# Far groups first in the first expert layer, near norms inside its passes, and key tile 0 masked by TensorE

## The chip, the core and the metric

One NeuronCore of a Trainium2 chip runs the whole kernel, in one launch. Its engines are TensorE (PE, with weight loads shown as PEld), VectorE (DVE), ScalarE (ACT), GpSimd (POOL) and SyncE (SP), which issues most DMAs. They run their own instruction streams and wait for each other by semaphores. The metric is the device time in microseconds; lower is better.

## The reference

The input is four images of 64 channels and 56 x 56 pixels, and four texts of 32 tokens with 64 features. A convolutional tokenizer turns an image into 3136 tokens, the text is appended, and 3168 tokens of 64 features then pass four residual blocks:

```python
h = jnp.concatenate([_L0_tok_ref(x, ...), txt], axis=1)
h = h + _L0_attn_ref(_layernorm(h), edge_index, ...)   # 8 heads, masked by edges + diagonal, norm at its end
h = h + _L0_ffn_ref(_layernorm(h), ...)                # 16 experts, top 2, relu, norm at its end
h = h + _L1_attn_ref(_layernorm(h), Wq, Wk, Wv)        # 1 head, see below
h = h + _L1_ffn_ref(_layernorm(h), ...)                # 8 experts, top 2, gelu
```

The edges of the first attention only join tokens below 512. Tokens from 512 on ("far") see themselves alone, so their attended value is their own value; tokens below 512 ("near") need real attention. The second attention has a softmax over queries:

```python
mask = jnp.triu(jnp.ones((n, n), dtype=x.dtype), k=1)
s = (jnp.einsum('bnd,bmd->bnm', q, k) - (1.0 - mask) * 10000000000.0) * scale
s = jax.nn.softmax(s, axis=1)
```

Key m is summed over the queries n < m. Key 0 has no such query, so all its scores are shifted alike and the softmax over them is uniform.

## The kernel before, in words

Tokens lie in tiles of 128 partitions: 25 tiles a batch (TPB), the last with 96 tokens, 100 tiles in all (T). `H` holds the residual stream and `Y` the normed copy that each block works on. The first four tiles of each batch (NEAR_T = 4) are near, the other 21 (FAR_T) far. The program is a row of stages; `stage_end` drains an engine and waits until all five engines have arrived.

**The near stage** (stage 3, `near_*`) is the first attention. Its inputs decide at run time between a near version, which is what runs here, and a general far version, each in its own conditional block (`near_or_far`, L2030). 64 units of two heads each go from scores (TensorE) through maximum (VectorE), exponential (ScalarE) and turning (TensorE) to the output, which VectorE adds to Y (L1757, semaphore `w_added`). Beside them run the far tokens' two layer norms in four rounds: VectorE takes statistics (L1691) and factors, ScalarE the root, GpSimd applies them (L1443 to L1447). Each token needs two norms in a row: norm of Y, times gamma, added to H, and then norm of H into Y, the input of the expert layer. At the end of the stage VectorE does both norms for the 16 near tiles (L1764 to L1780): statistics, moments, root on ScalarE (`deviations`, L1383), factors, and four operations over 128 x 1024 elements in the first norm, two in the second. Then comes `stage_end(e, 3)`.

**The expert layer** (`ffn`, called as f0 with norms=True) works in groups of 8 tiles (SUP), 13 groups (NSUP), the last of 4 tiles. Group s takes E = 16 passes, one an expert; pass n = s * 16 + x. The loops start two groups early (LEAD = 2) for the gating of the first groups: TensorE turns the tiles (`xt_turn`, L916), ScalarE copies, TensorE makes logits (L923), VectorE picks the two best experts (`gate_step`, L1132 to L1179) with an exponential of ScalarE between (L1106), TensorE turns the gates (L929), SyncE stores them and loads them back spread over partitions (L885, L894). In a pass, TensorE makes the hidden product (L940, two hidden banks), ScalarE applies relu (L1091), TensorE makes the output (L952, YB = 3 output banks), VectorE multiplies by the gate (L1238, called the weighted sum here), and GpSimd adds to the group's total (L1266). TensorE works in pairs of passes and two passes ahead: for x = 0, 2, 4, ... it issues hidden n + 2 and n + 3, then output n and n + 1. Hidden n waits for activation n - 2, output n for weighted sum n - 3. ScalarE takes activation n as soon as hidden n is there. Other steps hang behind the pass at which the loops name them (`norms_after` and the like). GpSimd opens the layer with adding the second norm's beta to all of H (L1256), four operations of 25 tiles each.

**The second attention** (`a1_*`) goes over key tiles j of each batch, and for each over up to four spans s of queries (a unit). Scores (L2210) go to one of two pairs of PSUM banks, VectorE takes the maximum over queries (L2384), ScalarE the exponential (L2297), GpSimd scales the values (L2148), and six units later TensorE multiplies them (L2232). Scores of unit u wait for the exponential of unit u - 2. A tile's diagonal part is masked by TensorE, which adds a bf16 matrix through an identity (L2215, L2219). Key tile 0 is different, as key 0 needs another constant (MASK_ALL) than the rest: VectorE adds the mask while it copies the scores from PSUM to SBUF (L2377 to L2381), and the maximum and the exponential read the copy. There are four such units a batch, three of 1024 queries and one of 96.

## Time and profile before

| | |
|---|---|
| median of 3 runs | 1752.67 us (1749.87 to 1753.97) |
| the profiled execution | 1748.35 us |
| its span, first to last instruction | 1746.6 us |
| granted TensorE clock, mean | 0.951 of full |
| TensorE busy | 1513.5 us, 87% of the span |
| VectorE, ScalarE, GpSimd busy | 1198.3, 1025.7, 756.5 us |

The page gives busy times, the span in 40 slices of 43.7 us, the queues, the chain that ended last, and the costliest groups of instructions. The windows view gives the same busy times for stretches that one chooses, the timeline lists instructions in order of time, and the source view gathers all instructions of a line. TensorE's busy time is partly modelled, so it is read together with the gaps and with the granted clock. The stages of this execution: tokenizer until about 260 us, near stage until 521, first expert layer until 981, second attention until 1488, second expert layer until the end.

### The profile page before, as it was taken

How to read it: one execution, taken by the hardware profiler on the slowest of the kernel's cores; microseconds unless marked ns; L12 is line 12 of the kernel's file. 1: busy time of each engine (PE TensorE's matmuls, PEld its weight loads, DVE VectorE, ACT ScalarE, POOL GpSimd, SP SyncE). 2: the span in 40 equal slices, each digit the busy share in tenths (PEclk: the TensorE clock that was granted, in tenths of full speed). 3: DMA queues.
4: the chain of work that ended last, by engine and by line, in shares of the span. 5: the costliest groups of instructions: out<-in, count | busy, mean ns of one | idle time of the engine just before them, and what ended most of it. 6: DMA issues, size and time to landing. Idle time of an engine off the chain costs nothing. (4 is left out here: it accounts for less than half of the span.)

```text
span 1746.6 us, 24722 instructions
## 1 busy us (share of the span) xinstructions
PE 1513.5 (87%) x8256; PEld 667.8 (38%) x8256; DVE 1198.3 (69%) x2539; ACT 1025.7 (59%) x1762; POOL 756.5 (43%) x777
## 2 busy tenths in 40 slices
PE   0999975988846999999999689989999899599998
PEld 0666655544522333333333343323333233233333
DVE  4466678878755677777777455656666666588885
ACT  1444444766723587777777335545555455688875
POOL 2666772656204556656656102111121111355555
PEclk9999988999977999999999789999999999799999
DMA  9544020000004755565555000000000000365665
GB/s 233 105 79 79 2 94 4 1 1 1 1 2 102 155 135 124 123 135 127 131 127 118 1 1 0 1 1 1 1 1 1 1 1 1 80 129 112 142 131 120
DMA packets 92181, 113.65 MB, mean 65 GB/s; under 512 B 42809, under 2 KB 48657, under 8 KB 90769
## 3 DMA queue, kind: packets, MB, share of 16 engines
q1 hardware_dynamic: 84664, 107.14, 28.7%
q10 hardware_dynamic: 3288, 4.80, 0.9%
q8 instruction: 69, 1.13, 0.3%
q0 software_dynamic: 4096, 0.07, 0.2%
q14 instruction: 64, 0.52, 0.1%
HBM read 92.92 MB, written 8.78 MB: 58 GB/s over the span
## 5 line engine op out<-in xcount | busy, mean ns | idle before, releaser
L1266 POOL TENSOR_TENSOR f_total<-f_total,f_term 128x512 f32<-128x512 f32 (+1 forms) x286 | 360.5, 1261 | 289.9 <-DVE f_term L1238 274.7
L1091 ACT ACTIVATE f_hid<-bank,bias 128x1024 f32<-128x1024 f32 (+1 forms) x312 | 326.1, 1075 | 87.1 <-PE bank L940 84.9
L940 PE MATMUL bank<-f_XT,f_w 64*128 64x512 f32 (+1 forms) x1248 | 313.2, 613 | 13.4 <-ACT f_hid L1091 13.3
L2384 DVE TENSOR_REDUCE a_nm<-bank 128x1 f32<-128x1024 f32 (+5 forms) x204 | 206.0, 1023 | 138.9 <-PE bank L2210 76.3
L2297 ACT ACTIVATE a_prb<-bank,a_nm 128x1024 f32<-128x1024 f32 (+5 forms) x204 | 194.5, 954 | 169.6 <-DVE a_nm L2384 168.8
L952 PE MATMUL bank<-f_hid,f_w 128*64 128x512 f32 (+1 forms) x1248 | 291.9, 588 | 0.2 <-DVE f_term L1238 0.2
L1238 DVE SCALAR_TENSOR_TENSOR f_term<-bank,bias,f_wb 128x512 f32<-128x512 f32 (+1 forms) x286 | 205.8, 725 | 109.3 <-PE bank L952 95.6
L2210 PE MATMUL bank<-a_QT,a_KT 64*128 64x512 f32 (+4 forms) x848 | 211.6, 572 | 40.9 <-ACT a_prb L2297 38.8
L2148 POOL TENSOR_SCALAR a_vs<-Y,a_fc,a_tot 128x64 f32<-128x64 f32 x192 | 72.6, 393 | 324.4 <-DVE a_tot L2350 318.2
L2232 PE MATMUL bank<-a_prb,a_vs 128*64 128x512 f32 (+4 forms) x848 | 182.4, 537 | 0.9 <-POOL a_vs L2148 0.9
L940 PEld LDWEIGHTS bank<-f_XT,f_w 64*128 64x128 f32 x1248 | 104.5, 187 | 159.0 <-ACT f_hid L1091 77.9
L526 POOL DMA_INDIRECT edge_cells_dram<-edge_one,edge_cell x128 | 138.4, 1081 | 60.6 <-issue 34.2
L952 PEld LDWEIGHTS bank<-f_hid,f_w 128*64 128x64 f32 x1248 | 75.7, 136 | 196.6 <-issue 159.3
L2210 PEld LDWEIGHTS bank<-a_QT,a_KT 64*128 64x128 f32 x848 | 70.4, 190 | 161.9 <-ACT a_prb L2297 138.6
L690 DVE TENSOR_TENSOR gated<-gate,img_col 128x448 f32<-128x448 f32 x112 | 64.9, 621 | 68.5 <-ACT gate L636 68.5
L1626 ACT ACTIVATE a_prob<-bank,a_nmax 128x512 f32<-128x512 f32 x128 | 81.0, 686 | 44.7 <-DVE a_nmax L1734 43.4
L2232 PEld LDWEIGHTS bank<-a_prb,a_vs 128*64 128x64 f32 x848 | 56.1, 137 | 97.3 <-issue 71.9
L1734 DVE TENSOR_REDUCE a_nmax<-bank 128x2 f32<-128x1024 f32 x64 | 77.9, 1218 | 18.4 <-PE bank L1507 17.8
L1516 PE MATMUL bank<-ident,a_prob 128*128 128x128 f32 x512 | 74.3, 285 | 15.6 <-ACT a_prob L1626 13.4
L636 ACT ACTIVATE gate<-bank,bias 128x448 f32<-128x448 f32 x140 | 76.6, 637 | 5.9 <-PE bank L569 2.4
L1516 PEld LDWEIGHTS bank<-ident,a_prob 128*128 128x128 f32 x512 | 63.4, 148 | 33.4 <-ACT a_prob L1626 18.5
L625 ACT ACTIVATE h<-bank,bias 128x224 f32<-128x224 f32 x28 | 12.5, 447 | 103.1 <-PE bank L558 103.1
(291 smaller groups left out, 2136.1 us busy)
## 6 DMA issues: line engine op xcount, KB each, us to landing
f_wb<-f_gates_dram SPq DMA_DIRECT2D x156, 512.0 KB, 6.8
edge_cells_dram<-blank ACTq DMA_DIRECT2D x4, 1024.0 KB, 10.0
img_row<-img_col SPq DMA_DIRECT2D x4, 841.0 KB, 12.4
img_col<-img_col SPq DMA_DIRECT2D x4, 840.8 KB, 8.9
img_row<-img_col SPq DMA_DIRECT2D x4, 826.5 KB, 15.5
img_col<-in_x_dram SPq DMA_DIRECT2D x4, 784.0 KB, 8.4
edge_cells<-edge_cells_dram SPq DMA_DIRECT2D x3, 1024.0 KB, 8.2
out_dram<-H SPq DMA_DIRECT2D x9, 256.0 KB, 10.2
```

The source lines that it names most:

```text
L526: e.indirect_dma_start(out=cells_dram[w][:, :], out_offset=bass.IndirectOffsetOnAxis(ap=edge_cell[:, j:j + 1], axis=0), in_=edge_one[:, :] ...
L940: mm = e.matmul(hidden_bank[n % 2][:, h, 0:w], w1[h * D:(h + 1) * D, x, :], XT[h * D:(h + 1) * D, s * BANK:s * BANK + w], start=True, stop ...
L952: mm = e.matmul(out_bank[n % YB][h * D:(h + 1) * D, 0:w], w2[:, x, :], hid[n % HR][:, h, 0:w], start=True, stop=True, skip_group_check=True)
L1091: e.activation(hid[n % HR][:, :, 0:w], hidden_bank[n % 2][:, :, 0:w], func, bias=bcol(name + "_b1", x)).then_inc(S["act_done"], 1)
L1238: e.scalar_tensor_tensor(out=dst[:, 0:w], in0=out_bank[n % YB][:, 0:w], scalar=bcol(name + "_b2", x), in1=wb[n // QUAD % WB_SLOTS][:, x % ...
L1266: e.tensor_tensor(total[s % 2][:, 0:w], total[s % 2][:, 0:w], term[k % TR][:, 0:w], ALU.add).then_inc(S["summed"], 1)
L1516: mm = e.transpose(bank[4 + i][:, k * P:(k + 1) * P], prob[(2 * u + i) % PR][:, k * P:(k + 1) * P], ident[:, :])
L1626: e.activation(prob[n % PR][:, :], bank[2 * (u % 2) + i][:, :], ACT.Exp, bias=nmax[:, n:n + 1]).then_inc(G["exp_ready"], 1)
L2210: mm = e.matmul(score_bank(u)[:, h, 0:ws[h]], KT[h * D:(h + 1) * D, t, :], QT[h * D:(h + 1) * D, c:c + ws[h]], start=True, stop=not diag, ...
L2232: mm = e.matmul(bank[4 + s][h * D:(h + 1) * D, 0:ws[h]], vs[u % VR][:, :], prb[u % R][:, h, 0:ws[h]], start=(j == 0), stop=(j == TPB - 1), ...
L2297: e.activation(p, src, ACT.Exp, bias=nm[t % RT][:, s:s + 1], accum_out=sm[t % RT][:, s:s + 1]).then_inc(Z["exp_ready"], 1)
L2384: e.tensor_reduce(nm[t % RT][:, s:s + 1], src, axes, ALU.max, negate=True).then_inc(Z["max_ready"], 1)
```

## The change

- The groups of the first expert layer are taken in another order. Groups 1, 2, 4 and 5, which hold far tiles only, come first, then 0, 3, 6 and the rest in order.
- The near tokens' two norms leave the end of the near stage. They become 14 steps of VectorE behind passes 2, 3, 5 to 9, 12, 13 and 15 to 19 (NEAR_AT = 2 plus the list NEAR_AT_STEPS), with their two roots on ScalarE behind its activations of passes 4 and 14. The first group with near tiles is turned in pass 40 and waits for `near_normed`.
- The barrier between near stage and expert layer is gone (STAGES 6 to 5). In its place TensorE waits for the last output addition, GpSimd for the last scores, and each group's turning waits for `far_normed` of its batch.
- The second norm's beta is added to far rows of H by GpSimd in the near stage, behind each batch's second norm, and to near rows by VectorE as one of the 14 steps.
- Buffers of the near stage are laid out so that the expert layer's don't collide with those still in use. The far version is adapted; it doesn't run here.
- Key tile 0 of the second attention is masked by TensorE: a bf16 matrix for the diagonal square through the identity, and for all other queries a product of one row of key constants with one row of ones. VectorE's maximum and ScalarE's exponential then read PSUM.

The core of the diff, in which the moved functions `far_rows`, `near_rows` and `near_over_d` and the far version's parts are left out:

```diff
@@ near_norm, new
+        NEAR_STEPS = 14
+        def near_norm(e, ch, step):
+            y, h = near_rows(Y), near_rows(H)
+            k, part = divmod(step, NEAR_STEPS // 2)
+            src, m, st = (Y, H)[k], near_mom[k], near_st
+            if part == 0:
+                if k == 0:
+                    e.wait_ge(ln_beta, B)
+                for b in range(B):
+                    for t in range(NEAR_T):
+                        last = e.bn_stats(st[:, b * NEAR_T + t, :], src[:, b * TPB + t, :])
+                ch.link(last)
+            elif part == 1:
...
+                e.tensor_scalar(m[:, 3, :], m[:, 2, :], 1.0 / D, LN_EPS, ALU.mult, ALU.add).then_inc(n_var, 1)
+            elif part == 2:
+                e.wait_ge(n_std, 2 + k + 1)
+                ch.link(e.reciprocal(m[:, 3, :], m[:, 3, :]))
...
+            elif part == 3:
+                ch.link(e.tensor_tensor(y, (y, h)[k], near_over_d(k, 3), ALU.mult))
+            elif part == 4:
+                shifted = e.tensor_tensor(y, y, near_over_d(k, 4), ALU.add)
+                if k == 0:
+                    ch.link(shifted)
+                else:
+                    shifted.then_inc(S["near_normed"], 1)
+            elif part == 5:
+                if k == 0:
+                    ch.link(e.tensor_tensor(y, y, near_over_t(0), ALU.mult))
+                else:
+                    ch.link(e.tensor_tensor(h, h, near_over_t(3), ALU.add))
+            elif k == 0:
+                ch.link(e.tensor_tensor(h, h, y, ALU.add))
+
+        def near_deviation(e, k):
+            v = near_mom[k][:, 3, :]
+            e.wait_ge(n_var, B + k + 1)
+            e.activation(v, v, ACT.Sqrt).then_inc(n_std, 1)
@@ ffn
+        LATE_GROUPS = 4
+            ORDER = list(range(NSUP))
+            if norms:
+                early = [g for g in ORDER[:-1] if all(t % TPB >= NEAR_T for t in range(g * SUP, (g + 1) * SUP))][:LATE_GROUPS]
+                ORDER = early + [g for g in ORDER if g not in early]
+            NEAR_AT = 2
+            NEAR_AT_STEPS = [0, 1, 3, 4, 5, 6, 7, 10, 11, 13, 14, 15, 16, 17]
@@ xt_turn
+                    else:
+                        first, last = ORDER[s] * SUP, ORDER[s] * SUP + 2 * pairs(s) - 1
+                        e.wait_ge(S["far_normed"], last // TPB + 1)
+                        if first % TPB < NEAR_T or last // TPB > first // TPB:
+                            e.wait_ge(S["near_normed"], 1)
@@ c_scalar
                             norms_after(s, x)
+                            if s * E + x - NEAR_AT in (NEAR_AT_STEPS[1] + 1, NEAR_AT_STEPS[8] + 1):
+                                near_deviation(e, (s * E + x - NEAR_AT) // (NEAR_AT_STEPS[8] + 1))
@@ c_vector
                             norms_after(s, x)
+                            if live(s) and s * E + x - NEAR_AT in NEAR_AT_STEPS:
+                                near_norm(e, near_ch, NEAR_AT_STEPS.index(s * E + x - NEAR_AT))
@@ c_gpsimd
-                if norms:
-                    for b in range(B):
-                        e.tensor_tensor(rows_of(H, b), rows_of(H, b), over_t(3), ALU.add).then_inc(S["beta"], 1)
@@ near_gpsimd
+                    else:
+                        shifted.then_inc(S["far_normed"], 1)
+                        e.tensor_tensor(h, h, over_t(3, FAR_T), ALU.add).then_inc(S["beta"], 1)
+            e.wait_ge(G["s_ready"], NU0)
@@ near_tensor
+            e.wait_ge(G["w_added"], B)
@@ near_scalar
-            for k in range(2):
-                deviations(e, near_mom[k], NROUND + k)
@@ near_vector (the whole norm of L1771 to L1780)
-            y, h = near_rows(Y), near_rows(H)
             e.wait_ge(G["w_added"], B)
...
@@ near_or_far
-            stage_end(e, 3)
@@ a1_tensor, scores
                         mm = e.matmul(score_bank(u)[:, h, 0:ws[h]], KT[h * D:(h + 1) * D, t, :], QT[h * D:(h + 1) * D, c:c + ws[h]],
-                                      start=True, stop=not diag, skip_group_check=True)
+                                      start=True, stop=not diag and j > 0, skip_group_check=True)
+                if j == 0:
+                    for h in range(2):
+                        own = P if s == 0 and h == 0 else 0
+                        if own:
+                            e.matmul(score_bank(u)[:, h, 0:own], ident_bf[:, :], later0, start=False, stop=True, skip_group_check=True)
+                        if ws[h]:
+                            mm = e.matmul(score_bank(u)[:, h, own:ws[h]], past_keys, all_queries[:, 0:ws[h] - own],
+                                          start=False, stop=True, skip_group_check=True)
@@ a1_scalar
-                src = p if j == 0 else region(score_bank(u), j, s)
+                src = region(score_bank(u), j, s)
@@ a1_vector
-                if j == 0:
-                    if u >= R:
-                        e.wait_ge(Z["attended"], u - R + 1)
-                    p = region(prb[u % R], j, s)
-                    if s == 0:
-                        masked.mark(e.tensor_tensor(p[:, 0, 0:P], src[:, 0, 0:P], laterf[:, :], ALU.add))
-                        masked.mark(e.tensor_scalar(p[:, 0, P:BANK], src[:, 0, P:BANK], first_key[:, :], None, ALU.add))
-                        masked.link(e.tensor_scalar(p[:, 1, :], src[:, 1, :], first_key[:, :], None, ALU.add))
-                    else:
-                        masked.link(e.tensor_scalar(p, src, first_key[:, :], None, ALU.add))
-                    src = p
```

## Rows read from the trace of the kernel before

A timeline row gives the start in us, the duration of the merged piece in us, the engine, the line, the operation with its tiles, the count, and in brackets how long the engine had been idle and who released it. A windows row gives the length, the busy time of PE, PEld, DVE, ACT and POOL with instruction counts, the granted TensorE clock as a share of full speed, the DMA share and GB/s.

**Rows 1.** Windows view by stage: the gap between attention and expert layer, then the layer itself:

```profile
503.00:545.00 42.00, 6.61 (x27) 5.35 (x29) 28.15 (x74) 3.39 (x7) 14.44 (x6) 0.50 0.03 7
...
545.00:968.00 423.00, 416.68 (x1852) 141.15 (x1852) 312.37 (x611) 310.33 (x494) 248.82 (x195) 0.99 0.59 131
```

**Rows 2.** Timeline of the end of attention, until the barrier lets TensorE start:

```profile
502.44 0.42 DVE L1757 TENSOR_TENSOR Y<-Y,bank 128x256 f32<-128x256 f32 x1 [1.82 <-PE bank L1554]
...
502.90 2.12 DVE L1771 BATCH_NORM_STATS2 near_norm_stats<-Y 128x6 f32<-128x64 f32 x16
...
506.10 0.22 ACT L1383 ACTIVATE near_norm_moments<-near_norm_moments 128x16 f32<-128x16 f32 x1 [3.25 <-DVE near_norm_moments L1372]
...
517.07 1.22 DVE L1777 TENSOR_TENSOR Y<-Y,near_norm_moments 128x1024 f32<-128x1024 f32 x1
...
521.50 1.11 PE L916 MATMUL bank<-ident,Y 128*128 128x128 f32 x4 [19.10 <-DVEq L181]
```

**Rows 3.** Timeline of the barrier behind the first expert layer, for comparison:

```profile
980.53 1.06 ACT L1022 ACTIVATE Y<-Y,f_cs 128x64 f32<-128x64 f32 x4 [0.24 <-DVE f_cs L1005]
...
981.69 1.97 PE L2160 MATMUL bank<-ident,Y 128*128 128x128 f32 x8 [13.92 <-SPq L181]
```

**Rows 4.** Timeline of the expert layer's preamble, up to its first weighted sum:

```profile
521.78 14.19 POOL L1256 TENSOR_TENSOR H<-H,gb 128x1600 f32<-128x1600 f32 x4
...
525.42 0.29 DVE L1143 TENSOR_TENSOR f_LG<-bank,f_gb 128x128 f32<-128x128 f32 x1 [7.13 <-PE bank L923]
...
529.03 3.52 DVE L1134 TENSOR_TENSOR f_oh<-f_oh,f_place 128x128 f32<-128x128 f32 x1
...
538.29 0.21 ACT L1106 ACTIVATE f_red<-f_red 128x8 f32<-128x8 f32 x1 [13.68 <-DVE f_red L1161]
...
544.93 0.29 DVE L1143 TENSOR_TENSOR f_LG<-bank,f_gb 128x128 f32<-128x128 f32 x1 [4.72 <-PE bank L923]
...
549.01 0.21 ACT L1106 ACTIVATE f_red<-f_red 128x8 f32<-128x8 f32 x1 [0.95 <-DVE f_red L1161]
...
552.54 0.75 DVE L1238 SCALAR_TENSOR_TENSOR f_total<-bank,bias,f_wb 128x512 f32<-128x512 f32 x1 [3.56 <-PE bank L952]
```

**Rows 5.** Timeline of passes 2 to 5, then of passes 12 to 17:

```profile
554.38 2.12 ACT L1091 ACTIVATE f_hid<-bank,bias 128x1024 f32<-128x1024 f32 x2 [1.81 <-PE bank L940]
...
556.25 1.61 DVE L1238 SCALAR_TENSOR_TENSOR f_term<-bank,bias,f_wb 128x512 f32<-128x512 f32 x2 [0.80 <-PE bank L952]
...
557.25 1.99 PE L940 MATMUL bank<-f_XT,f_w 64*128 64x512 f32 x8
...
577.77 1.99 PE L940 MATMUL bank<-f_XT,f_w 64*128 64x512 f32 x8
...
580.45 0.17 DVE L1161 TENSOR_TENSOR f_red<-f_red 128x8 f32<-128x8 f32 x1
```

**Rows 6.** Windows view of attention, where TensorE paused for about 2.7 us:

```profile
460.00:464.00 4.00, 1.35 (x10) 0.94 (x8) 2.72 (x5) 3.96 (x6) 1.82 (x1) 1.00 0.00 0
...
464.00:468.00 4.00, 3.95 (x17) 2.91 (x17) 0.00 (x0) 2.23 (x4) 3.92 (x3) 0.57 0.00 0
```

**Rows 7.** Source view of line 1012: durations are minimum, median and maximum in ns:

```profile
L1012 DVE TENSOR_TENSOR H<-H,Y x13: 425/691/1095, 619.1 to 977.4; 128x512 f32<-128x512 f32 x12, 128x256 f32<-128x256 f32 x1
```

**Rows 8.** Timeline of TensorE in attention: two bf16 mask products, and what follows:

```profile
482.69 0.60 PE L1507 MATMUL bank<-mask,ident_bf 128*128 128x512 bf16 x2
...
483.13 1.04 PE L1516 MATMUL bank<-ident,a_prob 128*128 128x128 f32 x8
```

**Rows 9.** Timeline of the second batch's start in the second attention:

```profile
1146.37 0.29 DVE L2377 TENSOR_TENSOR a_prb<-bank,a_laterf 128x128 f32<-128x128 f32 x1 [1.21 <-PE bank L2210]
...
1147.88 1.22 DVE L2384 TENSOR_REDUCE a_nm<-a_prb 128x1 f32<-128x1024 f32 x1
...
1152.22 1.28 DVE L2381 TENSOR_SCALAR a_prb<-bank,a_first 128x1024 f32<-128x1024 f32 x1
...
1156.08 0.49 PE L2210 MATMUL bank<-a_QT,a_KT 64*128 64x128 f32 x4 [1.77 <-ACT a_prb L2297]
```

More of the change, by code:

```diff
@@ L148, in build @@
         any_far = sb("any_far", [1, 1], I32)
+        near_st = sb("near_norm_stats", [P, B * TPC, 6])
+        near_mom = [sb(f"near_norm_moments{j}", [P, 5, B * TPC]) for j in range(2)]
         n_fac = sb("n0_factors", [P, 2, T])
@@ L714, in build @@
         ctx_n = ExitStack()
-        stat = sb("stat", [P, 4, T], F32, ctx_n)
-        squares = [sb(f"squares{j}", [P, TPB, D], F32, ctx_n) for j in range(2)]
+        stat = sb("stat", [P, 4, B * (TPB - TPC)], F32, ctx_n)
+        squares = [sb(f"squares{j}", [P, TPB - TPC, D], F32, ctx_n) for j in range(2)]
         ctx_n.close()
@@ L779, in norm_scalar @@
                     e.wait_ge(ln_dve, k * LN_LINKS + MEANS_AT + b - 1)
-                e.activation(squares[b % 2][:, :, :], rows_of(Y, b), ACT.Square).then_inc(ln_squared, 1)
+                e.activation(squares[b % 2][:, :, :], far_rows(Y, b), ACT.Square).then_inc(ln_squared, 1)
             e.wait_ge(ln_var, k + 1)
@@ L2028, in near_only, with near_or_far @@
                 near(e)
-        def near_or_far(e, near, far_, norm0=None, norm1=None, norm2=None):
+        def near_or_far(e, near, far_, norm0=None, norm1=None, norm2=None, after=None):
             beyond = e.value_load(any_far[0:1, 0:1])
@@ L2035, in near_or_far @@
             with e.If(beyond > 0):
-                for k, step in enumerate((norm0, lambda: far_(e), norm1, norm2)):
+                for k, step in enumerate((norm0, lambda: far_(e), norm1, norm2, after)):
                     if k >= 1:
@@ L2041, in near_or_far, with far_done_gpsimd @@
                         step()
-            stage_end(e, 3)
+        def far_done_gpsimd(e):
+            e.sem_inc(S["far_normed"], B)
+            for b in range(B):
+                e.tensor_tensor(far_rows(H, b), far_rows(H, b), over_t(3, FAR_T), ALU.add).then_inc(S["beta"], 1)
         f0 = ffn("f0", E0, f0_w1, f0_w2, f0_g, f0_gb, "relu", Y, True, {n: 0 for n in (*S, *range(WB_SLOTS))})
@@ L2131, in a1_gpsimd @@
             e.memset(laterf[0:1, :], MASK_ALL).then_inc(Z["set"], 1)
+            e.memset(all_queries, 1.0).then_inc(Z["set"], 1)
+            e.wait_ge(Z["set"], 8)
+            e.tensor_copy(later0, laterf[:, :]).then_inc(Z["set"], 1)
+            e.wait_ge(Z["set"], 9)
             for i in range(B):
@@ L2245, in turn_out @@
                     mm.then_inc(Z["o_turned"], 1)
-            e.wait_ge(Z["set"], 7)
+            e.wait_ge(Z["set"], 9)
             e.wait_ge(Z["k_copied"], len(STEPS))
@@ L2363, in add_out @@
                         e.tensor_tensor(h, h, bank[4 + s][0:LAST, 0:D], ALU.add).then_inc(Z["o_added"], 1)
-            e.wait_ge(Z["set"], 7)
-            masked = Chain(e, Z["masked"])
             for u, (i, j, s) in enumerate(UNITS):
@@ L2409, in _ @@
             near_only(e, near_sync)
-            stage_end(e, 3)
             f0["c_sync"](e, None)
-            for stage in range(4, 6):
+            for stage in range(3, 5):
                 stage_end(e, stage)
```

123 lines of the change are left out of this document (60 added, 63 removed).

## The prediction, made before the changed kernel ran

> **What bounds the kernel now.** I read the page's slices first: TensorE is busy nearly everywhere, with one hole at about 500 to 545 us, between the first attention and the first expert layer. The windows view puts a number on it: from 503 to 545 TensorE works 6.61 of 42 us at half clock, while in the expert layer behind it, it is busy 416.68 of 423 us at full clock [rows 1]. So the hole can be shortened, and whatever is put into the layer must not stop TensorE, for that layer has no slack of its own. The timeline of the hole shows what fills it. VectorE adds the last attention output at 502.44, then norms the near tokens alone until 517.07 + 1.22 = 518.29, and TensorE's first transpose comes at 521.50 [rows 2]. Then comes the preamble: gating of two groups until the first weighted sum at 552.54 [rows 4]. The second attention is a latency chain instead: scores, maximum, exponential, next scores over two pairs of banks; at a batch's start VectorE's masks stand in it [rows 9].
>
> **The near norms leave the hole.** With groups of far tokens first, the first transposes wait only for far norms, done long before, and for the last output addition, which ends at 502.44 + 0.42 = 502.86. What went from 502.90 to 518.29 is off the path: 15.4 us [rows 2]. The 3.2 us from 518.29 to 521.50 are not the barrier as such: the one behind the expert layer lets TensorE start 0.1 us after the last ACT instruction, 981.59 to 981.69 [rows 3]. What differs is that each engine leaves one conditional block and jumps over another, long one. The change keeps that, and on TensorE the jump comes behind the new wait for the output addition. Its cost there isn't shown; the bounds are 0.1 and 3.2, and I take 3.2, the nearer row. So the first transposes come at 506.1, 15.4 us earlier.
>
> **GpSimd's beta additions leave the preamble.** Four additions over all of H run from 521.78 for 14.19 us. Beside them one small VectorE step of group 0's gating takes 3.52 us; the whole chain from bias (525.42) to exponential (538.29) takes 12.87 us, the same chain of group 1 takes 544.93 to 549.01, 4.08 us [rows 4]. In the changed kernel the far part is added in attention, behind each batch's second far norm, where GpSimd has nothing else queued, and the near part is a VectorE step. This gives back 8.8 us. If the additions still ran beside the gating, these 8.8 would stay. The rest of the preamble, with its table load, gate store and the eight loads of SyncE, keeps its length: SyncE waits for the copied gates and not for the barrier. Part one saves 15.4 + 8.8 = 24.2 us.
>
> **The near norms enter the passes.** VectorE gets 14 steps at passes 2, 3, 5 to 9, 12, 13 and 15 to 19. Their work is the old one, 15.4 us, against free time of about 2.5 us in each pair of passes: hidden products 6 and 16 start 20.5 us apart, 4.1 us a pair, of which two sums take 1.6 [rows 5]. Three banks of output let a sum be late before TensorE notices: sum 2 ends at 557.0, and the output that takes its bank again, number 5, starts behind hidden 6 and 7 and output 4 at about 557.25 + 2.0 + 0.9 = 560.1, 3.1 us later. The densest stretch outside the two places below, passes 16 to 19, holds some 4 us of norm and 1.5 us of gating in two pairs, so I cost VectorE's work itself at nothing. If that cover went, the excess over 3.1 us would be the price.
>
> **The new waits of ScalarE do cost.** The square roots stand behind ScalarE's activation of pass 4 and of pass 14, one pass behind the VectorE step that they wait for (3 and 13). But ScalarE runs two passes ahead of VectorE: the activation of pass 4 belongs to products that are issued before the outputs of pass 2. Behind the waiting root stands activation 5, and TensorE's hidden product 7, with all products behind it, waits for that one. Place one: sum 2 starts at 556.25 and takes 0.75, statistics and moments take 506.10 - 502.90 = 3.2, sum 3 between them 0.75, the root 0.22, activation 5 half of 2.12: it ends at 562.3. Hidden product 7 started at 557.25 + 1.0 = 558.2. Stall: 4.1 us. Place two: the gating steps of pass 12 end at 580.45 + 0.17 = 580.6; then 3.2 + 0.75 + 0.22 + 1.1 give 585.9, against hidden product 17 at 577.77 + 1.0 = 578.8. Stall: 7.1 us. All durations are from [rows 2, 5]. The root's table load is covered by the wait; the one for the next exponential, at pass 16, fits into ScalarE's slack. Then the clock: after a pause of 2.7 us in attention the window of 4 us behind it was granted 0.57, full in the window ahead [rows 6]. That is half speed for 3.4 us and 1.7 us lost; I take the same after each stall, 3.4 us (bounds 0 and 5). Given back in all: 4.1 + 7.1 + 3.4 = 14.6 us.
>
> The Trainium skill (TensorE: Matmul & The Clock Gate, section Architectural detail) states that ScalarE's queue is strictly first in, first out, the page's rule that speaks against this change. By it nothing passes the waiting root, and the sum is the one above; if a later activation could overtake it, both stalls would be gone and the result would be the first rival's. No row here shows an activation overtaking another.
>
> **Key tile 0 is masked by TensorE.** Sixteen units, four a batch, lose a VectorE pass. At the start of the second batch the mask of unit 0 takes 1146.37 to 1147.88, 1.5 us, and that of unit 2 1.28 us; both lie on the way to the scores of 1156.08 [rows 9]. TensorE gets about 1,024 columns of bf16 for each: two products of 512 take 0.44 us from start to start of what follows [rows 8], 0.9 at half clock. 2.8 - 0.9 = 1.9 us, of which I keep 1.7, as unit 1's maximum moves behind its own mask products. Three batches give 5.1; the first, at half clock, 2.8 - 1.8 = 1.0. Together 6.1 us (bounds 0 if TensorE's chain was late anyway, and 9 if the shorter pauses also keep its clock up). The set-up on GpSimd gets two small instructions, done long before the scores. The lifted wait of VectorE for a free probability buffer is one that ScalarE already makes.
>
> **Sum.** 24.2 - 14.6 + 6.1 = 15.7 us. The profiled execution took 1748.35 us (span 1746.6), so it would take 1732.7. The runs' median is 1752.67, 4.3 above it; the same difference taken off gives 1737.0.
>
> **Rivals.**
> First, the roots stop nothing (their values come in time, or the activation isn't blocked). Then 14.6 us are not given back, less 1 us for VectorE's crowding: a gain of 29.3, 1723.4. For it speaks that the layer's own square roots cause no visible stall; against it that those stand three passes or more behind their VectorE step. Chance 0.12.
> Second, the forecast's mechanisms with cheaper ends: the jump is hidden ahead of the wait (3.1 us) and the clock stays up in the stalls (3.4 us): 1730.5. Against it stand the 3.2 us of [rows 2], which VectorE paid at its jump, and the clock in [rows 6]. Chance 0.2.
> Third, VectorE and GpSimd block each other. Eight near steps are operations with two SBUF inputs over 1,024 elements, amid GpSimd's sum of every pass. If each waits for a whole sum, and a sum over 512 elements costs 14.19 / 4 x 512 / 1600 = 1.1 us [rows 4], 9 us come on top, and TensorE runs out of banks: 1746. For it: 3.52 us for a small step in [rows 4]; against it: additions of this kind in the running layer take 0.69 us in the median and 1.10 at most [rows 7], so 0.4 apiece. Chance 0.1. The Trainium skill (SBUF, State Buffer, section SBUF: two separate sides) states that the port pair of the two is an exclusive lock, held for a whole instruction, when VectorE reads two inputs from SBUF; [rows 4] agree with 3.52 us, [rows 7] show it seldom.
> Fourth, the masks were not on the path: 6.1 us less, 1743. Chance 0.1.
> Fifth, slower than before: the clock. After the second stall TensorE stays at half level for long, at the price of 0.5 us for each us. It decides from 31 us more at half level on (31 x 0.5 = 15.7, the forecast's whole gain), and 38 us make 1756. Against it: the long hole was followed by a layer at 0.99 [rows 1]. Chance 0.03.
> Last, the change may not shorten the hole at all, since a far norm is late or the jump costs more. No row speaks for it, and in program order all far norms are queued ahead of the last attention output. I give it 0.01.
>
> **How the numbers follow.** The forecast, 1737, has 0.44. Its own bounds (clock 0 to 5, jump 0.1 to 3.2, masks 0 to 9) reach from 1728 to 1745. The range takes in the second, most of the third and the fourth rival: 1725 to 1746. Faster by over 0.2% (3.5 us, about what a measurement of this kernel tells from no change): 0.92; within it 0.05, from the tail of the third rival and from the last one; slower 0.03.
>
> **What would show it.** TensorE's transposes of line 916 at 506 and not 503; the chain from bias to exponential at 4 us for the first group too; the first weighted sum at about 528.4; two pauses of TensorE in the layer's first 20 passes, of 4 and 7 us, released by ScalarE, with ScalarE idle until VectorE's moments; a granted clock of half behind each; from the second pause on the old pace. In the second attention, maxima read from banks only and batch starts shorter by 1 to 2 us. The forecast is wrong if there are no such pauses (then 1723), or if sums of VectorE come late in passes 6 to 9 and 16 to 19.

## The result, and the profile after

The changed kernel takes 1738.66 us (median of 5 runs, 1736.91 to 1740.74) against 1753.94 us before (5 runs, 1749.87 to 1755.88): a ratio of 0.9916, 95% interval 0.9901 to 0.9932. It is 15.3 us faster; 1737.0 was forecast, a range of 1725 to 1746. The profiled execution took 1737.71 us, 0.95 below its median, where that of before, 1748.35, lies 5.6 below the 1753.94 of its five runs (4.3 below the 1752.67 of the three that were known to the forecast).

Both traces, cut at the same events. Each row is the time from the event of the row above to its own, so the change of one step can be read from one row:

```
us                                            before     after    change
start to the end of the last output addition  502.86    504.63     +1.8
... to first transposes of the layer           18.64      3.81    -14.8
... to first weighted sum                      31.04     22.18     -8.9
... to the layer's last turn of totals        414.54    432.79    +18.2
... to the second attention's first scores     67.15     67.45     +0.3
first to last scores                          440.1     432.4      -7.7
last scores to the end                        272.3     272.6      +0.3
span                                         1746.6    1735.9     -10.7
```

So the hole became 23.7 us shorter, the layer took 18.2 back, and the second attention gave 7.7. The page of the kernel after, first the span and the engines, then two rows of the costliest groups (busy time, mean ns of one, idle time before, what ended most of it):

```profile
span 1735.9 us, 24760 instructions
...
PE 1528.3 (88%) x8288; PEld 670.7 (39%) x8288; DVE 1181.5 (68%) x2516; ACT 1027.4 (59%) x1763; POOL 759.0 (44%) x779
...
L1016 PE MATMUL bank<-f_XT,f_w 64*128 64x512 f32 (+1 forms) x1248 | 315.4, 616 | 26.6 <-ACT f_hid L1167 26.5
...
L2268 PE MATMUL bank<-a_QT,a_KT 64*128 64x512 f32 (+4 forms) x848 | 211.6, 570 | 27.5 <-ACT a_prb L2364 25.4
```

The windows view of the kernel after: the stretches of [rows 1], then the two pauses and what follows them (length; busy PE, PEld, DVE, ACT, POOL; granted clock; DMA share; GB/s):

```profile
503.00:545.00 42.00, 24.14 (x84) 11.21 (x86) 17.26 (x65) 13.31 (x17) 3.87 (x3) 0.66 0.50 106
545.00:968.00 423.00, 405.19 (x1801) 136.72 (x1797) 323.91 (x628) 303.68 (x488) 249.87 (x192) 0.98 0.54 121
...
536.00:540.00 4.00, 0.46 (x4) 0.00 (x0) 3.63 (x16) 0.20 (x2) 1.76 (x2) 0.99 1.04 209
540.00:544.00 4.00, 2.93 (x8) 0.82 (x10) 0.00 (x0) 3.00 (x5) 0.00 (x0) 0.50 0.52 108
544.00:548.00 4.00, 4.00 (x14) 1.15 (x12) 1.92 (x4) 0.43 (x2) 1.64 (x2) 0.66 0.87 199
...
564.00:568.00 4.00, 0.56 (x4) 0.00 (x0) 3.79 (x20) 0.00 (x0) 1.20 (x1) 0.90 0.51 101
568.00:572.00 4.00, 0.00 (x0) 0.00 (x0) 3.07 (x12) 0.76 (x2) 1.33 (x1) 0.50 0.00 0
572.00:576.00 4.00, 3.49 (x8) 1.04 (x10) 0.00 (x0) 3.96 (x5) 0.00 (x0) 0.50 0.00 0
576.00:580.00 4.00, 4.00 (x16) 1.12 (x14) 2.76 (x4) 0.99 (x1) 2.48 (x2) 0.82 0.00 0
580.00:584.00 4.00, 4.00 (x18) 1.18 (x16) 2.94 (x9) 2.33 (x4) 0.05 (x1) 1.00 0.84 223
```

TensorE is busy for 24.14 us of the old hole where it had 6.61, and for 405.19 us of the layer's 423 where it had 416.68. It stands nearly still from 536 to 540 and from 564 to 572, and works at half clock for a few microseconds behind each.

The timeline of the kernel after, over the same events as [rows 2, 4, 5], and the two pauses:

```profile
502.95 1.22 PE L1622 MATMUL bank<-a_wo_bd,a_attT 128*128 128x128 f32 x4 [0.47 <-ACT a_attT L1711]
...
504.21 0.42 DVE L1823 TENSOR_TENSOR Y<-Y,bank 128x256 f32<-128x256 f32 x1 [2.23 <-PE bank L1622]
...
508.44 1.12 PE L992 MATMUL bank<-ident,Y 128*128 128x128 f32 x4 [4.28 <-issue]
...
512.27 0.29 DVE L1221 TENSOR_TENSOR f_LG<-bank,f_gb 128x128 f32<-128x128 f32 x1 [7.65 <-PE bank L999]
...
516.37 0.21 ACT L1182 ACTIVATE f_red<-f_red 128x8 f32<-128x8 f32 x1 [6.17 <-DVE f_red L1239]
...
530.62 0.75 DVE L1317 SCALAR_TENSOR_TENSOR f_total<-bank,bias,f_wb 128x512 f32<-128x512 f32 x1 [3.56 <-PE bank L1028]
...
537.98 1.33 POOL L1343 TENSOR_TENSOR f_total<-f_total,f_term 128x512 f32<-128x512 f32 x1 [1.55 <-DVE f_term L1317]
...
538.22 1.12 DVE L831 SCALAR_TENSOR_TENSOR near_norm_moments<-near_norm_moments 128x16 f32<-128x16 f32 x1
...
539.80 0.21 ACT L859 ACTIVATE near_norm_moments<-near_norm_moments 128x16 f32<-128x16 f32 x1 [4.92 <-DVE near_norm_moments L834]
...
541.07 2.08 PE L1016 MATMUL bank<-f_XT,f_w 64*128 64x512 f32 x4 [4.61 <-ACT f_hid L1167]
...
571.24 0.21 ACT L859 ACTIVATE near_norm_moments<-near_norm_moments 128x16 f32<-128x16 f32 x1 [9.30 <-DVE near_norm_moments L834]
...
572.51 2.08 PE L1016 MATMUL bank<-f_XT,f_w 64*128 64x512 f32 x4 [7.95 <-ACT f_hid L1167]
```

The transposes come 3.81 us behind the addition's end (504.63) with nobody named but "issue": no semaphore released them. From bias to exponential group 0 now takes 4.1 us. Each pause is a chain of three rows: ScalarE idle until VectorE's moments (L834), the root (L859), then TensorE released by ScalarE's activation (L1167) after 4.61 and 7.95 us of idle time.

**In the second attention** the gain can be read batch by batch, since every tile's maximum has its row. Against the first scores, the tiles behind each batch's start come earlier by 0.5 us in the first batch, 3.6 in the second, 4.7 in the third and 7.7 in the fourth, and between the starts this moves by no more than 0.03. So the four starts gave 0.5, 3.1, 1.2 and 3.0 us. The windows view shows why two gave more. The second batch's start before:

```profile
1150.00:1154.00 4.00, 3.29 (x13) 0.84 (x14) 3.86 (x7) 1.62 (x4) 1.50 (x4) 1.00 0.00 0
1154.00:1158.00 4.00, 2.23 (x13) 1.12 (x15) 1.81 (x5) 2.35 (x7) 0.00 (x0) 0.93 0.00 0
1158.00:1162.00 4.00, 4.00 (x17) 1.23 (x13) 0.89 (x3) 0.20 (x1) 0.00 (x0) 0.65 0.00 0
```

And after, where all windows from 1142 to 1170 have the clock at 1.00:

```profile
1150.00:1154.00 4.00, 3.84 (x24) 1.67 (x22) 0.84 (x3) 1.88 (x7) 0.00 (x0) 1.00 0.00 0
1154.00:1158.00 4.00, 2.76 (x21) 1.82 (x19) 2.85 (x8) 2.80 (x7) 1.91 (x5) 1.00 0.00 0
```

Before, the clock fell behind the pauses of the second batch's start, at a cost of 4 x 0.07 + 4 x 0.35 = 1.7 us, and likewise in the fourth (0.93 over 25 us, 1.75 us); in the third it stayed up (1.00). Without that share the three starts gave 1.4, 1.2 and 1.3 us. This split is worked out from the windows; no run changes the clock alone. Why the first start gave only 0.5 us is open.

### The profile page after: what moved, and what is told of

It is laid out like the page before. It is cut to its first block and busy times, and to the rows that moved or that the text cites. A ratio compares the mean times of both kernels' runs of the same rounds, so it can differ in the third digit from the quotient of the medians.

```text
span 1735.9 us, 24760 instructions
## 1 busy us (share of the span) xinstructions
PE 1528.3 (88%) x8288; PEld 670.7 (39%) x8288; DVE 1181.5 (68%) x2516; ACT 1027.4 (59%) x1763; POOL 759.0 (44%) x779
## 5 line engine op out<-in xcount | busy, mean ns | idle before, releaser
L1343 POOL TENSOR_TENSOR f_total<-f_total,f_term 128x512 f32<-128x512 f32 (+1 forms) x286 | 365.4, 1278 | 328.1 <-DVE f_term L1317 312.5
L1167 ACT ACTIVATE f_hid<-bank,bias 128x1024 f32<-128x1024 f32 (+1 forms) x312 | 326.4, 1075 | 90.1 <-PE bank L1016 88.1
L2437 DVE TENSOR_REDUCE a_nm<-bank 128x1 f32<-128x1024 f32 (+5 forms) x220 | 221.7, 1020 | 157.8 <-PE bank L2268 76.3
L2364 ACT ACTIVATE a_prb<-bank,a_nm 128x1024 f32<-128x1024 f32 (+5 forms) x220 | 209.4, 953 | 186.1 <-DVE a_nm L2437 185.2
L1584 PE MATMUL bank<-ident,a_prob 128*128 128x128 f32 x512 | 75.7, 288 | 13.9 <-ACT a_prob L1695 11.9
L627 ACT ACTIVATE h<-bank,bias 128x224 f32<-128x224 f32 x28 | 12.5, 448 | 103.3 <-PE bank L560 103.3
```

The source lines that it names most:

```text
L1167: e.activation(hid[n % HR][:, :, 0:w], hidden_bank[n % 2][:, :, 0:w], func, bias=bcol(name + "_b1", x)).then_inc(S["act_done"], 1)
L1343: e.tensor_tensor(total[s % 2][:, 0:w], total[s % 2][:, 0:w], term[k % TR][:, 0:w], ALU.add).then_inc(S["summed"], 1)
L1584: mm = e.transpose(bank[4 + i][:, k * P:(k + 1) * P], prob[(2 * u + i) % PR][:, k * P:(k + 1) * P], ident[:, :])
L2364: e.activation(p, src, ACT.Exp, bias=nm[t % RT][:, s:s + 1], accum_out=sm[t % RT][:, s:s + 1]).then_inc(Z["exp_ready"], 1)
L2437: e.tensor_reduce(nm[t % RT][:, s:s + 1], src, axes, ALU.max, negate=True).then_inc(Z["max_ready"], 1)
```

## The experiments

In all of them the kernel after is the base, and the label names what differs. Each ratio is to runs of the kernel before taken beside it, so it is to be held against the 0.9916 of the kernel after, with its interval of 0.9901 to 0.9932. Where an effect lies in one stage, that stage's interval in the trace shows it with less noise than the whole time does. "The layer" is the time from the first weighted sum to the last turn of totals. The two kernels that leave work out (no near norms, no sums) only show what that work costs.

**Are the roots' places what the layer gives back?** Theory: the pauses come from where the roots stand in ScalarE's queue. Rival: VectorE has too much to do.

```diff
-            NEAR_AT_STEPS = [0, 1, 3, 4, 5, 6, 7, 10, 11, 13, 14, 15, 16, 17]
+            NEAR_AT_STEPS = [0, 1, 5, 6, 7, 8, 9, 12, 13, 17, 18, 19, 20, 21]
+            ROOTS_AT = [6, 18]
-                            if s * E + x - NEAR_AT in (NEAR_AT_STEPS[1] + 1, NEAR_AT_STEPS[8] + 1):
-                                near_deviation(e, (s * E + x - NEAR_AT) // (NEAR_AT_STEPS[8] + 1))
+                            if s * E + x - NEAR_AT in ROOTS_AT:
+                                near_deviation(e, ROOTS_AT.index(s * E + x - NEAR_AT))
```

> The changed kernel (1738.7 us) with both roots and the steps behind them later: roots behind ScalarE's activations of passes 8 and 20, the VectorE steps of the near norms at passes 2, 3, 7 to 11, 14, 15 and 19 to 23. Same work, same engines. Theory (the roots block activations 5 and 15, and both pauses of TensorE and the half clock behind them come from that): the pauses of 4.6 and 8.0 us go, first weighted sum to the layer's last product falls by about 18 us, and the time is 1738.7 - 18 = about 1721. Rival (VectorE is overfull with the near norms and the shared SBUF access, and the pauses are its lateness): the work is as large as before, so at most a few us are won, 1734 or more. In between: crowding of VectorE takes over with up to 3 us of new pauses, 1724.

Measured: 1723.19 us, ratio 0.9848 (0.9828 to 0.9869). By the ratios that is 11.9 us under the kernel after, by the medians 15.5. The layer takes 417.58 us from the first weighted sum to the last turn instead of 432.79. In its first 20 passes one pause over 1 us is left, at an exponential that VectorE's gating had made late; the timeline of this kernel:

```profile
558.26 0.21 ACT L1183 ACTIVATE f_red<-f_red 128x8 f32<-128x8 f32 x1 [1.41 <-DVE f_red L1240]
...
559.52 0.70 PE L1017 MATMUL bank<-f_XT,f_w 64*128 64x512 f32 x2 [1.35 <-ACT f_hid L1168]
```

The norms' work is all there, only the roots and what needs them stand later: 15.2 of the 18.2 us are back, where all of them were expected.

**One activation more between step and root.** The dose, with VectorE's steps untouched: both positions + 2 instead of + 1.

```diff
-                            if s * E + x - NEAR_AT in (NEAR_AT_STEPS[1] + 1, NEAR_AT_STEPS[8] + 1):
+                            if s * E + x - NEAR_AT in (NEAR_AT_STEPS[1] + 2, NEAR_AT_STEPS[8] + 2):
```

> The changed kernel with each root one pass later only, behind activations 5 and 15 instead of 4 and 14; all VectorE steps where they are. Theory: hidden products 7 and 17 no longer wait, and products 8 and 18, due 2.8 us after them, wait instead. The pauses shrink by about 2.8 us each, from 4.6 to about 2 and from 8.0 to about 5; with the clock's part the give-back falls from 18 to about 11 us: 1732. Rival (VectorE overfull): nothing changes, 1738.7, as VectorE does the same in the same order.

Measured: 1730.13 us, ratio 0.9881 (0.9855 to 0.9906). The pauses shrink from 4.61 and 7.95 us to 1.89 and 5.23, by 2.7 each, and the layer takes 426.06 us, so it gives back 11.5. The timeline of this kernel:

```profile
541.77 3.29 PE L1016 MATMUL bank<-f_XT,f_w 64*128 64x512 f32 x8 [1.89 <-ACT f_hid L1167]
...
569.24 2.08 PE L1016 MATMUL bank<-f_XT,f_w 64*128 64x512 f32 x4 [5.23 <-ACT f_hid L1167]
```

**Do the near norms cost anything else?** Norm steps and roots left out; of step 11 only the raising of near_normed stays.

```diff
-                                near_norm(e, near_ch, NEAR_AT_STEPS.index(s * E + x - NEAR_AT))
+                                if NEAR_AT_STEPS.index(s * E + x - NEAR_AT) == 11:
+                                    near_norm(e, near_ch, 11)
-                                near_deviation(e, (s * E + x - NEAR_AT) // (NEAR_AT_STEPS[8] + 1))
```

> Leaves out both norms of the near tokens and their square roots (the near rows of Y and H stay as attention left them; only the semaphore is raised). It asks how much of the 18.25 us that the layer gave back (first weighted sum to last turn of the totals 432.79 us after, 414.54 before) is the norms' arithmetic beside the passes, and how much the place of the roots. Theory (the roots' place is nearly all of it): the layer takes 414.5 to 416 us, no pause of TensorE over 1 us in its first 20 passes, and the run lands at 1738.7 - 17 = 1721, at most 3 us below the kernel whose roots were only moved (1723.2). Rival (groups of later tokens first cost the layer something by themselves, or the norms' vector work costs several us even with the roots moved): a layer of over 418 us in this kernel, or a run below 1719.

Measured: 1719.23 us, ratio 0.981 (0.9794 to 0.9826), a layer of 415.68 us, no pause over 0.6 us in the first 20 passes. So the far groups in front cost at most 1.1 us (415.68 against 414.54 before), and of the 18.2 us given back 17.1 are the norms' doing.

**Why are the pauses longer than forecast?** GpSimd's sums of passes 1 to 20 left out.

```diff
+                            if norms and 1 <= s * E + x <= 20:
+                                e.sem_inc(S["summed"], 1)
+                                continue
                             e.tensor_tensor(total[s % 2][:, 0:w], total[s % 2][:, 0:w], term[k % TR][:, 0:w], ALU.add
```

> Leaves out GpSimd's additions of the weighted outputs in passes 1 to 20 of the expert layer (the waits and the semaphore stay, so the totals of the first two groups miss most of their terms); everything else as in the kernel after. It asks why the two pauses are longer than predicted (4.61 and 7.95 us of idle time against 4.1 and 7.1). Theory (VectorE's first operation with two SBUF inputs after each sum waits out GpSimd's addition, which starts 0.1 us behind it): the moments' SCALAR_TENSOR_TENSOR takes 0.17 us and not 1.12 and 1.13, the near norms' additions and products over 1,024 elements all take 1.22 us, the gate's comparison 0.29 and not 1.35; the pauses are 3.6 and 5.5 to 6 us, the layer from the first weighted sum to the last turn takes 429 to 431 us (432.8 after), the time 1735.5. Rival (that operation is slow by itself, GpSimd has no part): 1.12 us again, the pauses stay at 4.6 and 8, no change of the time.

Measured: 1732.24 us, ratio 0.9882 (0.9859 to 0.9905), a layer of 429.01 us. Its timeline:

```profile
536.27 0.17 DVE L831 SCALAR_TENSOR_TENSOR near_norm_moments<-near_norm_moments 128x16 f32<-128x16 f32 x1
...
538.17 2.08 PE L1016 MATMUL bank<-f_XT,f_w 64*128 64x512 f32 x4 [3.66 <-ACT f_hid L1167]
...
567.66 2.08 PE L1016 MATMUL bank<-f_XT,f_w 64*128 64x512 f32 x4 [6.10 <-ACT f_hid L1167]
```

The same operation over 16 elements takes 0.17 us instead of 1.12, all four operations over 1,024 elements of the first norm take 1.22, and the pauses are 0.95 and 1.85 us shorter. In the second pause more than the moments is shorter: gating operations ahead of it, 0.61, 1.37 and 0.93 us in the kernel after, all take 0.29. In the kernel after, the moments' operation began 0.24 us behind GpSimd's sum and ended as that ended (537.98 + 1.33 = 539.31, 538.22 + 1.12 = 539.34). Here VectorE's operation stood still until the sum was done. It goes the other way too: in the kernel after, a sum that starts at 550.63, 0.16 us behind a norm operation of 1,024 elements, takes 2.18 us and not 1.27, while the norm operation keeps its 1.22. The Trainium skill (SBUF — State Buffer, section SBUF: two separate sides) states that the port pair which the two share belongs to the one that starts first for its whole instruction, while the other waits; these rows agree.

**The beta additions back in the preamble**, behind the first transposes, for the far tiles:

```diff
-                        e.tensor_tensor(h, h, over_t(3, FAR_T), ALU.add).then_inc(S["beta"], 1)
...
                 e.memset(gates[:, :], 0.0).then_inc(S["cleared"], 1)
+                if norms:
+                    e.wait_ge(S["turned"], at["turned"] + 1)
+                    for b in range(B):
+                        e.tensor_tensor(far_rows(H, b), far_rows(H, b), over_t(3, FAR_T), ALU.add).then_inc(S["beta"], 1)
```

> The changed kernel with GpSimd's four beta additions over far rows taken out of the attention and put behind the first transposes of the expert layer, so that they run beside group 0's gating, as before the change. Theory (VectorE's small operations with two SBUF inputs wait for each GpSimd addition): the chain from bias to exponential grows from 4.1 to about 12 us, the first weighted sum comes 8 us later, and the time is about 1747. Rival (the gating was slow for another reason, such as its place behind the barrier): chain and time stay, 1739.

Measured: 1743.77 us, ratio 0.9951 (0.9932 to 0.9969). By the ratios that is 6.1 us over the kernel after, by the medians 5.1, where 8 were expected. From bias to exponential 11.74 us instead of 4.10, first transposes to first weighted sum 29.83 instead of 22.18. The timeline of this kernel, the same lock on a larger scale: three small operations that take 0.29 us alone take 2.67 to 2.98:

```profile
509.16 12.03 POOL L1337 TENSOR_TENSOR H<-H,gb 128x1344 f32<-128x1344 f32 x4 [19.80 <-PE bank L992]
...
512.43 2.87 DVE L1211 TENSOR_TENSOR f_oh<-f_LG,f_red 128x128 f32<-128x128 f32 x1
515.33 2.98 DVE L1212 TENSOR_TENSOR f_oh<-f_oh,f_place 128x128 f32<-128x128 f32 x1
...
518.67 2.67 DVE L1215 TENSOR_TENSOR f_oh<-f_place,f_red 128x128 f32<-128x128 f32 x1
```

**Key tile 0 masked by VectorE again**, with everything else of the change kept:

```diff
-                                      start=True, stop=not diag and j > 0, skip_group_check=True)
+                                      start=True, stop=not diag, skip_group_check=True)
...
-                src = region(score_bank(u), j, s)
+                src = p if j == 0 else region(score_bank(u), j, s)
...
+                if j == 0:
...
+                        masked.link(e.tensor_scalar(p, src, first_key[:, :], None, ALU.add))
```

> The changed kernel with key tile 0 masked by VectorE again, as before the change. Theory: the span from the second attention's first scores to its last grows back by the 7.7 us that the two traces differ by (440.1 against 432.4 us): about 1746. Rival (that difference comes from the granted clock, not from the masks): the span stays within 2 us of the changed kernel's, 1739.

Measured: 1745.25 us, ratio 0.9964 (0.9953 to 0.9975), 440.2 us from first to last scores, as before (440.1) and not 432.4. TensorE's pauses of the first batch are there again, 3.79 us as before (3.80) against 0.92:

```profile
1039.38 2.40 PE L2264 MATMUL bank<-a_QT,a_KT 64*128 64x512 f32 x6 [3.79 <-ACT a_prb L2351]
```

The kernel after:

```profile
1037.37 2.08 PE L2268 MATMUL bank<-a_QT,a_KT 64*128 64x512 f32 x4 [0.92 <-ACT a_prb L2364]
```

**The jump ahead of the wait.** TensorE's wait for the last addition moved out of the conditional block into the first transposes: the wait taken away is that at the end of near_tensor, the one kept is near_vector's.

```diff
-            e.wait_ge(G["w_added"], B)
...
             e.wait_ge(G["w_added"], B)
+            e.sem_inc(S["far_normed"], 1)
...
-                        e.wait_ge(S["far_normed"], last // TPB + 1)
+                        e.wait_ge(S["far_normed"], B + 1)
```

> TensorE no longer waits for the last output addition inside the conditional block; its first transposes wait for it instead (VectorE raises the far tokens' semaphore once more), so that the jump out of the block comes ahead of the wait. In the kernel after, TensorE's last output product begins at 502.95, the addition ends at 504.63, the first transposes begin at 508.44. Theory (the 3.8 us are the jump, and it starts when TensorE has nothing left to wait for): the first transposes come 3.8 us behind the start of the last product's issue, some 0.5 to 1.6 us earlier than now, 2.2 to 3.3 us behind the addition's end; time 1737.5 (1736.8 to 1738.2 if the kernel after gives 1738.7). Rival (the 3.8 us are paid behind any such wait, whatever is jumped over): still 3.8 us from the addition's end to the transposes, no change of the time.

Measured: 1736.67 us, ratio 0.9908 (0.9895 to 0.9922), whose interval overlaps that of the kernel after, so the times don't separate the two. The timeline of this kernel does:

```profile
504.95 0.71 PE L1622 MATMUL bank<-a_wo_bd,a_attT 128*128 128x128 f32 x4 [0.47 <-ACT a_attT L1709]
...
508.61 1.11 PE L992 MATMUL bank<-ident,Y 128*128 128x128 f32 x4 [2.95 <-issue]
```

From the last output product's start to the transposes 3.66 us instead of 5.49, behind the addition's end (506.12) 2.49 instead of 3.81. So some 3.7 us are TensorE's own way out of one block and over the other, and they fit a start at its last product: they run beside the addition if the wait stands behind them.

**The barrier put back** between near stage and layer, with the norms still in the passes; the new call stands on every engine, and the later stages count one up:

```diff
-        STAGES = 5
+        STAGES = 6
...
+            stage_end(e, 3)
             f0["c_tensor"](e)
```

> The barrier of all engines between the first attention and the expert layer is put back, everything else as in the kernel after. Theory (the barrier as such is nearly free, the engines' jumps are what costs): the end of the last output addition to the first transposes goes from 3.8 us to 3.9 to 4.8, the rest stays, 1739.2. Rival (the barrier was worth what its removal seems to bring, the 3.2 us that stood between the end of the norms and the first transposes before): 6.5 us or more to the first transposes, 1742.

Measured: 1738.99 us, ratio 0.9927 (0.9913 to 0.9941). The timeline of this kernel:

```profile
502.36 0.42 DVE L1823 TENSOR_TENSOR Y<-Y,bank 128x256 f32<-128x256 f32 x1 [1.72 <-PE bank L1622]
...
506.82 1.09 PE L992 MATMUL bank<-ident,Y 128*128 128x128 f32 x4 [4.50 <-PEq L183]
...
507.99 1.28 ACT L1177 ACT_TABLE_LOAD   x1 [6.43 <-PE bank L992]
```

The transposes come 4.04 us behind the addition's end, 0.2 more than in the kernel after and inside the 3.80 to 4.28 of the seven kernels that have the same wait and no barrier, so no cost of the barrier shows there. What I had not counted: ScalarE's table load, begun at 503.00 in the kernel after, comes behind the barrier and delays the first copy, so bias follows the transposes after 5.17 us and not 3.83. In the trace the barrier costs 1.6 us from the addition's end to the first weighted sum (27.55 against 25.99), of which 1.3 are the table load.

**A version that takes what was learned**: the norms' steps at passes 2, 3, 6 to 10, 17, 19, 24, 25, 30, 31 and 33, the roots behind the activations of passes 7 and 24, and TensorE's jump ahead of its wait.

```diff
+            NEAR_AT_STEPS = [0, 1, 4, 5, 6, 7, 8, 15, 17, 22, 23, 28, 29, 31]
+            ROOTS_AT = [5, 22]
...
```

> A version meant to beat both: the 14 norm steps at passes 2, 3, 6 to 10, 17, 19, 24, 25, 30, 31 and 33 (none in the gating passes 11 and 12), the two roots behind the activations of passes 7 and 24, each three or more activations behind the step it waits for, and the jump of TensorE ahead of its wait as in the kernel tried beside it. Theory: no pause of TensorE over 0.7 us in the first 35 passes, first weighted sum to last turn 414.5 to 416.5 us (417.6 with the roots only moved), first transposes as in the kernel beside it, time 1720 (1718 to 1722). Rival (VectorE is so crowded that norm steps in any pass cost their time): the layer stays at 417.6 or more, 1723.

Measured: 1719.83 us (5 runs, 1718.23 to 1721.77), ratio 0.9814 (0.98 to 0.9828): 32.7 us under the runs of before beside it (1752.56), and by the ratios 1.0% under the kernel after. The layer takes 416.80 us, 1.1 more than with no near norms at all and a little over the 414.5 to 416.5 expected. The time came as expected, but a pause over 0.7 us did remain: one gate turn behind a norm step of pass 31, 1.20 us, in this kernel's timeline:

```profile
601.86 0.30 PE L1006 MATMUL bank<-ident,f_gates 128*128 128x128 f32 x1 [1.20 <-DVE f_gates L1258]
```

## Why the prediction was nearly right, and where its terms were off

**The near norms leave the hole (15.4 forecast, 14.8 measured).** The 15.4 us went. The jump costs 3.8 us where I took 3.2 from [rows 2]; that row measured VectorE's way out, and TensorE's is longer. Of the two bounds the upper one was nearer but too low. With the wait moved, 1.3 us of it lie beside the addition; the barrier has no visible part in the transposes' time, and put back it costs 1.3 us at ScalarE's table load.

The Trainium skill (Advanced Engine Details and Errata, section Control Flow Timing) gives some 51 ns for a branch and 108 for a compare and branch. My estimate from these two figures, for a way out of one block and over another, is a few tenths of a microsecond; the trace shows 3.66 with nothing else to wait for, and the measurement decides. What fills the rest is open. Fetching of code at the far end is a candidate: the instruction queues move six packets (0.07 MB) between 500 and 510 us in the kernel after, but the trace does not say for which engine, and no run tried it.

**The beta additions leave the preamble (8.8 forecast, 8.9 measured).** Putting them back costs 7.65 us in the trace. Right, also in its mechanism.

**VectorE's own work at nothing.** 1.1 us when spread (the version above against the kernel with no near norms), 1.9 with the roots merely later (417.58 against 415.68), part of it a gating step made late (the pause of 1.35 us). A little over nothing, as far as this measures.

**The roots' two pauses (14.6 forecast, 18.2 measured).** This is the term that was mis-sized, while its mechanism was right: same places, same releasers, half clock behind each. In the traces, TensorE's hidden products behind the first pause stand 7.6 us later against the layer's start than before, behind the second 18.2, and it stays so to the layer's end. The first is some 4.8 us of pause and 2.8 of clock (forecast 4.1 and 1.7), the second 8.1 and 2.5 (7.1 and 1.7). The pauses are longer as VectorE's chain to the moments, and the gating ahead of the second, wait for GpSimd's sums: without them they are 3.66 and 6.10 us, shorter than forecast, and with them 4.61 and 7.95. I had priced the moments from [rows 2], where GpSimd stood still, and had seen in the third rival what was missing without putting it into this chain. The clock's share I took from a pause of 2.7 us in [rows 6]; behind these longer ones it stays at half for longer: 0.50 and 0.66 in the 8 us behind the first, 3.5 us at 0.50 and 4 at 0.82 behind the second.

That nothing passes the waiting root (the rule of ScalarE's queue in the forecast) held: ScalarE idles 4.92 and 9.30 us ahead of the roots, and its next activation follows only behind them, while the hidden product that this activation needs had been there (for the first root since 531.28 + 1.99 = 533.27, in the timeline of the kernel after).

**The masks (6.1 forecast, 7.7 measured).** 0.5 us in the first batch where 1.0 was forecast, 7.2 in the other three where 5.1 was. A start gives 1.3 us itself, less than the 1.7 I took. By the windows the excess is the clock, which before fell in two of three starts and now stays up, 1.7 us each; the kernel with VectorE's masks shows the same fall again (0.93, 1.00 and 0.93 over the 25 us of these three starts). This stood in the forecast as the upper bound's reason (9), not in its sum.

**Profile and median.** On the profiled executions the sum was 15.7 us and came out at 10.7, so its own forecast of 1732.7 missed 1737.71 by 5.0. 3.6 of that are the pauses, 0.6 the jump and 0.6 the stretches around the second attention, less 1.6 for the masks; 1.8 is the first attention, which the change does not touch there and which ended 1.8 us later. That end moves from one execution to the next: in the ten changed kernels it lies between 501.67 and 506.44 us, and at 502.78 with the barrier put back against 504.63 without, though nothing ahead of it differs. The profile of before had an early one, and lay 5.6 us under the median of its five runs. From the addition's end on, where the change acts, the two traces differ by 12.5 us: the sum was 3.2 too high there. The medians moved by 15.3 us, close to the sum of 15.7, and the 2.8 us between 12.5 and 15.3 stand in neither trace. So the closeness of 1737.0 to 1738.66 is in part luck.

**The rivals.** The first (roots stop nothing) is out: the pauses are there, and moving the roots removes them. The second (cheap ends) is out too: the clock fell and the jump was not hidden. The third named a true mechanism at too high a price (and counted eight large operations where the kernel has seven): of the 9 us the layer gets 3.8 back when GpSimd's sums are gone, 2.8 of it in the pauses, and the norms' large operations were lengthened by 0.4 us at most in the kernel after. The fourth (masks not on the path) is out by the kernel with VectorE's masks. The fifth is out: from 580 us on the clock is 1.00. The last is out: the hole is 14.8 us shorter.

## What to carry to other kernels

When a step is slipped into a pipelined loop, its position has to be set on every engine by what that engine has reached, not by the pass number: ScalarE ran two passes ahead of VectorE here, so a root "one pass later" in its queue stood ahead of the value it needed, and held up an engine that had nothing to do with it. The lead has to cover the longest chain: with one activation between step and root TensorE paused 4.61 and 7.95 us, with two 1.89 and 5.23, with four or five not at all. At 2.7 us an activation the second root needed about four, an estimate from these pauses; three was not tried. Lead alone was worth 15 of the 18 us. And price a short VectorE chain from rows in which GpSimd is at work beside it, as it will be in the loop, since each of its sums (1.3 us here) can hold up one operation until it ends.

## What I had not expected of the hardware

- A way out of a conditional block and over the next one costs TensorE 3.4 to 3.8 us that no semaphore shows ("issue" in the trace): 3.66 us from the last product's start to the next instruction in the kernel with the jump ahead, 3.41 in the last version, 3.81 behind the addition in the kernel after. It runs beside other engines' work if no wait stands ahead of it.
- A VectorE operation over 128 x 16 elements takes 0.17 us alone and 1.12 beside a GpSimd sum that began 0.24 us earlier.
- A pause of TensorE costs a second time: behind pauses of 4.6 and 8 us, 2.8 and 2.5 us are lost to the half clock. In the two batches of the second attention where the clock had fallen, taking VectorE's masks away gained more by the clock (1.7 us each) than by the masks' own time (1.3).
